# The first two expert tiles' rows built by 0/1 products, TensorE's expert offsets in two register loads, and new orders of the expert tiles

**Profiler page.** The page is one execution under the profiler, slowest core; times in us unless marked ns, Lnnn a source line. Parts: engine busy times, 40 slices in busy tenths (PEclk is TensorE's granted clock), DMA queues, the critical chain, the costliest instruction groups (busy, mean ns, idle before and its releaser), DMA issues. The chain is left out here.

```text
span 181.9 us, 4487 instructions
## 1 busy us (share of the span) xinstructions
PE 160.6 (88%) x1431; PEld 86.0 (47%) x1431; DVE 133.4 (73%) x524; ACT 105.2 (58%) x212; POOL 90.3 (50%) x186
## 2 busy tenths in 40 slices
PE   6799798999999999999998975999872989999950
PEld 2275386533444444434343354787761334545530
DVE  1865599899898989898464469787887849888620
ACT  3155647386777767675848353568544335666650
POOL 7284054554453535445355425477770777724442
PEclk9999999999999999999999999999995599999995
DMA  4997683603241505000000399201101133200000
GB/s 122 279 265 246 140 183 118 181 14 87 50 107 32 127 5 130 6 2 5 0 2 0 85 396 415 93 29 59 57 31 61 54 94 86 76 32 24 23 22 12
DMA packets 10835, 17.06 MB, mean 94 GB/s; under 512 B 1858, under 2 KB 8900, under 8 KB 10556
## 3 DMA queue, kind: packets, MB, share of 16 engines
q1 hardware_dynamic: 9596, 14.81, 26.9%
q0 software_dynamic: 800, 1.84, 3.5%
q10 hardware_dynamic: 416, 0.13, 0.4%
HBM read 12.97 MB, written 3.80 MB: 92 GB/s over the span
## 5 line engine op out<-in xcount | busy, mean ns | idle before, releaser
L760 DVE CUSTOM_DVE_ANT_0 scored<-ps,late_keys 128x512 bf16<-128x512 f32 (+3 forms) x128 | 55.4, 487 | 4.5 <-PE ps L1078 3.7
L461 ACT ACTIVATE probs<-ps 128x1024 f32<-128x1024 f32 (+3 forms) x64 | 42.0, 708 | 19.4 <-PE ps L1078 19.1
L635 POOL TENSOR_SCALAR_AFFINE_SELECT probs<-probs 128x256 f32<-128x256 f32 x64 | 25.7, 408 | 34.9 <-ACT probs L461 34.1
L1078 PE MATMUL ps<-ks,qs 72*128 72x512 bf16 (+3 forms) x128 | 29.5, 301 | 1.1 <-ACT ks L368 0.5
L1078 PE MATMUL ps<-qs,ks 74*128 74x512 bf16 (+3 forms) x128 | 27.2, 301 | 0.0
L1078 PE MATMUL ps<-probs,vg 128*32 128x512 f32 (+3 forms) x256 | 23.9, 445 | 0.2 <-POOL probs L635 0.2
L676 POOL DMA_INDIRECT out<-probs,token_at x10 | 10.3, 1032 | 12.7 <-DVE probs L1038 11.6
L1078 PEld LDWEIGHTS ps<-qs,ks 74*128 74x128 bf16 x128 | 9.9, 98 | 14.3 <-ACT probs L461 6.2
L1057 DVE COPY ks<-qs 128x704 f32 x30 | 14.7, 544 | 1.2 <-DVE unit_expert L1021 0.8
L1078 PEld LDWEIGHTS ps<-ks,qs 72*128 72x128 bf16 x128 | 10.7, 98 | 9.4 <-DVE mx L760 2.4
L670 POOL DMA_INDIRECT probs<-rows_dram,token_at x10 | 11.2, 1124 | 7.7 <-DVE token_at L1018 5.0
(11 more groups left out here) (190 smaller groups left out, 321.7 us busy)
## 6 DMA issues: line engine op xcount, KB each, us to landing
qs<-in_gate_up SPq DMA_DIRECT2D x1, 2816.0 KB, 9.2
qs<-q_parts_dram SPq DMA_DIRECT2D x21, 96.0 KB
ks<-k_parts_dram SPq DMA_DIRECT2D x21, 96.0 KB
ks<-in_down SPq DMA_DIRECT2D x1, 1536.0 KB, 12.5
k_parts_dram<-part SPq DMA_DIRECT2D x4, 256.0 KB, 2.6
rows_dram<-row SPq DMA_DIRECT2D x8, 128.0 KB
q_parts_dram<-part SPq DMA_DIRECT2D x6, 128.0 KB, 2.5
x_sb<-in_x SPq DMA_DIRECT2D x2, 256.0 KB, 4.6
```

The source lines that it names most:

```text
L461: nc.scalar.activation(probs[:, kt, 2 * pair:2 * pair + 2, kt * P:T], ps[:, bk:bk + 2, kt * P:T], ACT.Exp, scale=float(DH) ** -0.5).then_i ...
L635: nc.gpsimd.affine_select(out=blk, in_=blk, compare_op=ALU.is_ge, fill=0.0, base=0, pattern=[[0, 2], [1, P]], channel_multiplier=-1)\
L760: read = v.tensor_tensor_reduce(out=scored[:, u % 3, keys], in0=bank(unit_bank(i, u))[:, keys], in1=late_keys[:, T - w:T], scale=1.0, scal ...
L1078: return nc.tensor.matmul(o, lhs, rhs, start=start, stop=stop)
```

**Old kernel.**

| what | value |
|---|---|
| time, median of 3 runs | 184.25 us (183.83 to 185.24) |
| the profiled execution | 183.66 us, its span 181.9 us |
| TensorE busy in the span | 160.6 us (88%) |
| VectorE busy | 133.4 us (73%) |
| ScalarE busy | 105.2 us (58%) |
| GpSimd busy | 90.3 us (50%) |
| mean granted TensorE clock | 0.958 |

**Reference program.**

```python
x = x + attn(layernorm(x))                      # 16 heads of 8, causal
x = x + cross_attn(layernorm(x), ctx_768)       # 16 heads of 64, 32 context rows
h = layernorm(x)
expert = argmax(einsum('sbh,eh->sbe', h, router_w))      # E = 8 experts, I = 352
for e in range(8):
    xe = where(expert == e, h, 0.0)
    ye = einsum('sbi,hi->sbh', silu(xe @ gate_w[e].T) * (xe @ up_w[e].T), down_w[e])
    out = out + where(expert == e, ye, 0.0)
x = x + out
```

**Modification.**

- For the token tiles, VectorE makes a 0/1 matrix of 128 tokens x 256 slots (`one_hot`); TensorE multiplies the eight normalized tiles by them into bank 6, and so builds the transposed rows of expert tiles 0 and 1 without `token_at`. ScalarE copies them to `routed_t`.
- The gathers of all tiles stay, since their residuals are needed, but come in the order 2, 3, 4, 0, 5, 1, 6 to 9.
- VectorE counts the experts' ends within `slots_second`, writes the expert offsets before it makes the last one-hots, and the token list comes after them.
- TensorE loads the ten gate/up offsets in one register load and the ten down offsets in another, where each tile had a load of each kind.
- The copies for tiles 0 and 1 are shared out anew: ScalarE makes three of the six gate/up copies, and GpSimd two of tile 0's down copies.
- Eleven filler products become three and two, at two places. The orders of the tile steps on TensorE, ScalarE and VectorE are new.

```diff
+        one_hot = room[:, o0:o0 + NT * BW].rearrange("p (t w) -> p t w", t=NT)   # BW = 2 * 128
...
 # ScalarE
             def mx_a(n):
-                act.wait_ge(s["routed_tr"], n + 1)
-                if n >= 2:
-                    act.wait_ge(s["up_mm"], n - 1)
+                if n < BUILT:
+                    act.wait_ge(s["built_mm"], 1)
+                    copy(routed_t[:, n, :], bank(6)[:, n * P:(n + 1) * P]).then_inc(s["routed_t_ready"], 1)
+                    return
...
-            copy_down(0)
+            gate_up_offs = [tile_offsets(act, 0, n, (E - 1) * 2 * I) for n in range(2)]
...
+            copy_gate_up(0, 1)
+            mx_a(0)
+            copy_gate_up(0, 2)
+            mx_a(1)
+            copy_gate_up(1, 1)
+            mx_b(0)
             copy_down(1)
...
+            mx_b(1)
+            mx_c(0)
+            mx_a(2)
+            mx_c(1)
+            for n in range(2, NS + 1):
+                if n < NS:
+                    mx_b(n)
+                if n + 1 < NS:
+                    mx_a(n + 1)
+                if n >= 3:
+                    mx_c(n - 1)
+                if n < NS:
+                    copy_down(n)
...
 # GpSimd
+            for j in range(1, STRIPS - 1):
+                nc.gpsimd.tensor_copy(down_unit[:, 0, j - 1, :], down_sb[:, bass.ds(offs[j], IC * D)])\
+                    .then_inc(s["down_pool"], 1)
...
-            for n in range(NS):
+            for n in (2, 3, 4, 0, 5, 1, *range(6, NS)):
                 nc.gpsimd.indirect_dma_start(routed[:, n, :], None, rows_dram,
...
 # VectorE
+            def one_hots(lo, hi):
+
+                if lo == 0:
+                    dve.wait_ge(s["places_made"], 1)
+                for t in range(lo, hi):
+                    v.tensor_scalar(one_hot[:, t, :], slot_places[:], slot_f[:, t:t + 1], None, ALU.is_equal)\
+                        .then_inc(s["one_hot_ready"], 1)
...
                 if step == TA + 5:
                     tokens(0, TA)
+                    one_hots(0, TA)
+            at_places(0, 2)
             choose(1, TA, NT)
+            at_places(2, 4)
             slots_second()
...
+            experts_of_units()
+            dve.wait_ge(s["slot_step"], 9)
+            one_hots(TA, NT)
+            tokens(TA, NT)
+            at_places(4, NT)
...
+            copy_gate_up(0)
+            dve.wait_ge(s["tokens_mm"], 1)
+            v.tensor_copy(token_at[:], bank(0)[:, 0:NS]).then_inc(s["token_at_ready"], 1)
+            copy_gate_up(1)
+            copy_last_down(0)
+            copy_last_down(1)
+            for n in range(NS):
+                mx_b(n)
+                if n + 2 < NS:
+                    copy_gate_up(n + 2)
+                if n >= 3:
+                    mx_d(n - 3)
+                if n >= 2:
+                    copy_last_down(n)
...
 # TensorE
+            def find_first(which, most):
+
+                pe.wait_ge(s["experts_known"], which + 1)
+                registers = [pe.alloc_register(f"first{which}_{n}") for n in range(NS)]
+                pe.load(registers, unit_expert[0:1, which, 0:STRIPS * NS:STRIPS])
+                first[which] = [pe.snap(reg, donate=True, min_val=0, max_val=most) for reg in registers]
+
+            def build(lo, hi):
...
+                for t in range(lo, hi):
+                    pe.wait_ge(s["one_hot_ready"], t + 1)
+                    pe.wait_ge(s["xn3_ready"], t + 1)
+                    last = mm(bank(6)[:, 0:BW], xn3[:, t, :], one_hot[:, t, :], start=(t == 0), stop=(t == NT - 1))
+                if hi == NT:
+                    last.then_inc(s["built_mm"], 1)
...
-            tokens(0, TA)
             counts(1, TA, NT)
-            tokens(TA, NT)
+            build(3, TA)
+            tokens(0, 4)
             pe.wait_ge(s["ends_counted"], 1)
             mm(bank(4)[0:1, 0:NS * STRIPS], ends_past[:], ident[:, 0:NS * STRIPS]).then_inc(s["units_mm"], 1)
-            for _ in range(WARM_LATER):
-                mm(bank(2), warm[:, 0:P], warm[:])
+            filler(WARM_UNITS)
+            build(TA, NT)
+            find_first(0, (E - 1) * 2 * I)
+            tokens(4, NT)
+            filler(WARM_LAST)
...
-            for step in range(NS + 3):
-                if 1 <= step < NS:
-                    find_gate_up(step)
-                for fn, lag in ((mx_a, 0), (mx_b, 1), (mx_c, 2), (mx_d, 3)):
-                    if 0 <= step - lag < NS:
-                        fn(step - lag)
+            mx_b(0)
+            mx_b(1)
+            mx_c(0)
+            find_first(1, (E - 1) * IC * D)
+            mx_d(0)
+            mx_a(2)
+            mx_c(1)
+            for n in range(2, NS):
+                mx_b(n)
+                if n + 1 < NS:
+                    mx_a(n + 1)
+                if n >= 3:
+                    mx_c(n - 1)
+                if n == 2:
+                    mx_d(1)
+                elif n >= 4:
+                    mx_d(n - 2)
+            mx_d(NS - 2)
+            mx_c(NS - 1)
+            mx_d(NS - 1)
```

More of the change, by code:

```diff
@@ L60 @@
 WARM_AGAIN = 2
-WARM_LATER = 11
+WARM_UNITS = 3
+WARM_LAST = 2
+BUILT = 2
+BW = BUILT * P
 WARM = 12
@@ L167, in decoder_layer @@
         hidden_t = room[:, o0:o0 + 2 * IC * P].rearrange("p (n c q) -> p n c q", n=2, c=IC)
+        o0 = 4 * B * T
+        one_hot = room[:, o0:o0 + NT * BW].rearrange("p (t w) -> p t w", t=NT)
+        slot_places = sb("slot_places", [P, BW])
         o_sb = sb("o_sb", [P, T])
@@ L249, in decoder_layer @@
             gate_mm up_mm silu_done hidden_ready hidden_tr hidden_t_ready y_mm y_ready out_done0
-            out_done1 out_done2 out_done3 units_counted beyond_found old_slots beyond_chosen
-            shift_known units_placed bm_ready rstd2 rstd3 vg_ready xb_ready
+            out_done1 out_done2 out_done3 slot_step
+                 one_hot_ready places_made
+            built_mm gate_up_act down_pool bm_ready rstd2 rstd3 vg_ready xb_ready
             gate_up_copied down_copied last_down_copied""".split()
@@ L291, in decoder_layer, with gate_up_on_act @@
         STACK_ON_ACT = (0, 2, 4, 5, 6, 7)
+        def gate_up_on_act(n):
+            return (2, 1)[n] if n < 2 else 0
         def tile_offsets(engine, which, n, most):
@@ L529, in mx_a @@
             def mx_a(n):
-                act.wait_ge(s["routed_tr"], n + 1)
-                if n >= 2:
-                    act.wait_ge(s["up_mm"], n - 1)
+                if n < BUILT:
+                    act.wait_ge(s["built_mm"], 1)
+                    copy(routed_t[:, n, :], bank(6)[:, n * P:(n + 1) * P]).then_inc(s["routed_t_ready"], 1)
+                    return
+                act.wait_ge(s["routed_tr"], n - BUILT + 1)
+                act.wait_ge(s["up_mm"], n - 1)
                 copy(routed_t[:, n % 2, :], bank(0)[:, 0:P]).then_inc(s["routed_t_ready"], 1)
@@ L561, in _, with copy_gate_up @@
             act.wait_ge(s["experts_known"], 2)
-            copy_down(0)
-            copy_down(1)
-            for step in range(NS + 4):
-                for fn, lag in ((mx_a, 0), (mx_b, 1), (mx_c, 2)):
-                    if 0 <= step - lag < NS:
-                        fn(step - lag)
-                if 2 <= step - 2 < NS:
-                    copy_down(step - 2)
+            gate_up_offs = [tile_offsets(act, 0, n, (E - 1) * 2 * I) for n in range(2)]
+            def copy_gate_up(n, j):
+                copy(gate_up_unit[:, n, j - 1, :], gate_up_sb[:, bass.ds(gate_up_offs[n][j], 2 * I)])\
+                    .then_inc(s["gate_up_act"], 1)
+            copy_gate_up(0, 1)
[4 more added lines that the diff above has]
+            mx_b(0)
+            copy_down(1)
+            mx_b(1)
[11 more added lines that the diff above has]
+                    copy_down(n)
         @block.gpsimd
@@ L665, in _ @@
                     inv_std3(step - LN3_LAG)
+            pool.wait_ge(s["experts_in"], 32)
+            pool.wait_ge(s["experts_known"], 2)
+            offs = tile_offsets(pool, 1, 0, (E - 1) * IC * D)
+            for j in range(1, STRIPS - 1):
+                nc.gpsimd.tensor_copy(down_unit[:, 0, j - 1, :], down_sb[:, bass.ds(offs[j], IC * D)])\
+                    .then_inc(s["down_pool"], 1)
             pool.wait_ge(s["rows_out"], 16 * (NT + 1))
             pool.wait_ge(s["token_at_ready"], 1)
-            for n in range(NS):
+            for n in (2, 3, 4, 0, 5, 1, *range(6, NS)):
                 nc.gpsimd.indirect_dma_start(routed[:, n, :], None, rows_dram,
@@ L803, in routing_consts @@
                     .then_inc(s["consts_made"], 1)
+                v.scalar_tensor_tensor(out=slot_places[:].rearrange("p (a n) -> p a n", a=BW // RR),
+                                       in0=unit_index[:, 0:BW // RR].unsqueeze(2).to_broadcast([P, BW // RR, RR]),
+                                       scalar=float(RR),
+                                       in1=unit_index[:, 0:RR].unsqueeze(1).to_broadcast([P, BW // RR, RR]),
+                                       op0=ALU.mult, op1=ALU.add).then_inc(s["places_made"], 1)
```

(89 more changed lines are left out.)

**Outcome.** Faster: a run takes 0.64% less time than it did.

The changed kernel takes 183.31 us (median of 20 runs, 182.05 to 184.38) where the kernel before takes 184.19 us: a ratio of 0.9936, 95% interval 0.991 to 0.9961. That is 0.9 us off, where about 4 was forecast.

What follows compares the result with a forecast made beforehand. The prediction held that row loads and fillers, not weights, set tile 0's start, with VectorE close below in steady tiles. 3.5 - 2 + 1 + 0.7 and part of the low clock gave about 4 us off: 180.3 us, between 178.3 and 182.6.

Steps and rivals of the forecast that it cites:

- a way to the other side: Token list slips behind one-hots and ten-register load, TensorE stops until after 151, VectorE limits every tile: 185.5 us; no own chance.
- The chain up to the load: Before tile 0: slots known near 139.4, offsets near 139.8, last build product near 141.5.
- Tile 0 was to start 3.5 us earlier: First expert tile: needing only slots, one-hots and products, with first strips' weights near 143, it starts 3.5 us earlier.
- The low clock: Tiles 0 and 1: with five fillers, TensorE's clock probably stays largely low; 1.3 us of products each become 2.6, minus 2 us.
- The steady part: Later tiles, 3.06 us each: two register loads fewer per tile on TensorE save 0.15 us for six or seven tiles, 1 us.
- The floor that the prediction took from VectorE: Steady tiles: VectorE's own 2.75 us per tile lies close below 3.06, limiting the gain to 0.15 us a tile.
- The end: Last down products: ScalarE's copy comes one step earlier and the last two products are reordered, saving 0.7 us.
- The written terms: Whole kernel: 3.5 for tile 0's start, minus 2 for the clock, plus 1 steady, plus 0.7 at the end.
- a part of the low clock: Tiles 0 and 1: part of the 2 us clock loss counted as saved, unsized, to reach about 4 us off.
- the front: Routing to first tiles: tile 0 starts 3.5 us earlier, minus 2 us for the low clock in tiles 0 and 1.

**Why the prediction was wrong.**

The main cause is TensorE's load of ten offsets in one go, which the prediction named only as a way to the other side and gave no time in its sum. Such a load holds that engine's queue for 2.55 us: with the first load made twice, the idle time ahead of the last token products grew from 1.72 to 4.27 us, and the kernel took 186.11 us where the changed kernel took 183.01. With both loads turned back into single ones the kernel took 181.18 us, against 183.97 for the kernel before (only four executions, and an interval that overlaps that of the changed kernel). With VectorE's last results also put ahead of its last copies it took 180.74 us, at a ratio of 0.9818 (0.9765 to 0.9871) to the kernel before, clear of the changed kernel's 0.9936 (0.991 to 0.9961). So the idea was worth 2.5 to 3.4 us, and the loads took back half or more of it.

Step by step, on a trace of the changed kernel whose front is level with that of before (an execution of 181.89 us, below its median: 1.7 us shorter by the span, where the medians of those runs show 1.0):

- The chain up to the load came as forecast: slots known at 139.37 (139.4 forecast), offsets at 139.56 (139.8), last build product done at 141.44 (141.5).
- Tile 0 was to start 3.5 us earlier. It started 2.77 us earlier (143.88 against 146.65). With single loads it was 3.83. The step was right but for the load's 1.06 us.
- The low clock was to take back 2 us of that. There was such a cost, but the cause was not the one given. The forecast was that the clock, low before, would stay low for want of fillers. In fact the granted clock stood at 1.00 up to 144, through the builds and the load's idle 1.72 us, and fell to 0.50 (1.2 GHz) behind it. With single loads there was no such fall; tiles 0 and 1 took 2.81 us, not 4.20, up to tile 0's hidden transposes: 1.39 us for the low clock.
- By tile 4 the changed kernel is 0.93 us ahead; with single loads it is 2.87 us ahead. From tile 0's start to tile 4's it loses 1.84 us of its lead, near the 2 forecast, but that is luck: without the loads, at a clock of 1.00, it loses 0.96.
- The steady part was to give 1 us, 0.15 us a tile. It gave 1.50 us, from 2.97 to 2.60 us a tile between tiles 4 and 8. The floor that the prediction took from VectorE, 2.75 us, did not hold: from 160 to 170 us VectorE was busy 8.39 us, TensorE all 10. Of the 0.37 us, 0.14 come with taking the down loads out of the loop (2.74 us with both kinds single, 2.58 with the gate loads alone single). The other 0.23 go with the new order of the steps; no run took that order alone.
- The end was to give 0.7 us. It lost 0.54 (from tile 9's start to the last scatter 7.52 us against 6.98). VectorE's last weight copy waits for the same products as tile 7's result and stands ahead of it; the result comes 3.70 us after tile 9's start and the last three scatters follow at 1.29 us. Swapping hidden values and results alone left the time at 183.12 us. With results ahead of the copies and both loads single the end took 7.12 us, so part of the loss is VectorE's order; what it is worth in time is not settled.
- The written terms added to 3.2 us; "about 4" added a part of the low clock for which no row was given.

On this trace, then, the front brought 0.93 us where 1.5 was forecast, the steady part 1.50 where 1 was, the step from tile 8 to tile 9 lost 0.11, and the end lost 0.54 where 0.7 was to be gained: 1.78 us at the last scatter. So the end is the larger miss against the written sum, 1.24 us, and the load does not show there at its full size, since the forecast loss of 2 us for a clock that stays low stood in its place.

With only the first of the two loads taken out the kernel took 182.65 us, no measurable gain over the changed kernel: the second then stood bare for 2.14 us, and the clock fell behind it. With one load gone the other showed its price, so undoing one alone would have cleared the loads of a charge that both deserve.

The Trainium skill, "Runtime: NRT & Kernel Launch", section "Instruction fetch mechanics", says that a register load costs some 200 ns for each register even in bulk; it speaks of loads at launch, out of HBM. By it, an estimate for ten registers is 2.0 us. The runs here show 2.55 us for ten, out of SBUF, so they agree in kind and are higher.

**What to carry to other kernels.**

A register load on an engine's queue is work of that queue, though no busy share counts it: look for idle time put down to "issue" and for the load in the program at that place. Merging many small loads into one gathers their price at one spot, here ahead of the first tile, while the single gate and up loads it replaced had cost the steady tiles nothing that shows. Put such a load where the engine waits anyway, or load early only what the next tile needs. And take such stalls out together before judging one of them, since the next one may lie behind the first.

**What the runs showed of the hardware.**

- One load of ten registers took TensorE 2.55 us (from 1.72 to 4.27 us idle when doubled), some 0.26 us a register. Single gate and up loads one step ahead of their use cost the steady tiles nothing (2.58 us a tile against 2.60).
- A single down load in each tile, right ahead of its use, went with 0.16 us more a tile (2.74 us against 2.58).
- After idle stretches of 1.72 and 2.14 us on TensorE the granted clock fell to 0.50 some time later, while the engine was already busy again (idle from 142.1 to 143.8, low from 145.4 to 148.8). The price is thus paid by the products after the gap: 4.20 us against 2.81 for the same work. With the first load made twice and 4.27 us idle, the fall came the same way, at 147, after products had begun again at 146.28. With both loads single the clock stood at 1.00 through these tiles.
